# Larger score tiles, fewer spill copies and a new order of work in a two-layer encoder with a causal attention and experts

### What is the reference?

```python
x = relu(x.reshape(16, 375, 256) @ W1.T + b1) @ W2.T + b2
for l in range(2):
    h = ln(x, ln1_g[l], ln1_b[l])
    q, k, v = heads(h @ Wq[l].T + bq[l]), heads(h @ Wk[l].T + bk[l]), heads(h @ Wv[l].T + bv[l])
    x = x + merge(softmax(q @ k.T * 32 ** -0.5) @ v) @ Wo[l].T + bo[l]
    h = ln(x, ln2_g[l], ln2_b[l])
    x = x + relu(h @ Fw1[l].T + Fb1[l]) @ Fw2[l].T + Fb2[l]
q, k, v = split(layernorm(x) @ w_in.T)                 # 16 heads of 16
s = q @ k.T * 16 ** -0.5 + slope[head] * (key - query)   # -inf where key > query
x = x + merge(softmax(s) @ v) @ w_out.T
h = layernorm(x)
x = x + h + h @ expert_w[argmax(h @ gate_w.T)].T
```

### Which lines change?

The spill of each half of q and k writes its high and low part once each; before, the part that a fill needs twice was written twice. The columns of the q and k weights are put in another order on the host, so that the four heads of a group lie next to each other for each dimension, and a fill reads runs of four heads by all tokens. In the last attention the scores of four heads (first block of queries) or two heads (second block) share one bank of S; for these VectorE adds the mask to the diagonal blocks and then reduces, as two instructions; the third block stays one instruction per head. The plan goes through the blocks of queries first and the heads second, estimates transfers by their size and by one shared ring, estimates ScalarE by other constants, and orders the first loads anew.

```diff
+def together(p, i):
+    return (4, 2, 1)[i] if p == FIN else 1
 def act_us(n):
-    return .12 + n / 1200
+    return .145 + n / 1096
+LAND, KB_US = 1.0, 285
...
+        if eng == "sp":
+            s.lag = LAND + kb / KB_US + .5
...
-            add(("spill", J, m), "sp", 1.6, [("ql", J, m)], lag=3.0, drop=[("b", k)])
+            add(("spill", J, m), "sp", .95, [("ql", J, m)], kb=376, drop=[("b", k)])
...
-            for j in range(4):
-                for i in range(NT):
+            for i in range(NT):
+                w, n = together(p, i), TT * (i + 1) if fin else T
+                for j in range(0, 4, w):
...
-        begin["w", c] = {"W": -100, "0": -90, "1": begin[0, 6], "2": begin[1, 4]}.get(
-            name[0] if name[0] == "W" else name[-1], begin[1, 8])
+        begin["w", c] = {"W": -100, "qkv0": 1, "0": 12, "1": begin[0, 6], "2": begin[1, 4]}.get(
+            name[0] if name[0] == "W" else name if name == "qkv0" else name[-1], begin[1, 8])
+    begin["row", 0], begin["rank", 0], begin["ali", 0] = .5, begin[0, 3], begin[0, 5]
...
+            if e == "sp":
+                ring = max(ring, now + us + LAND) + s.kb / KB_US
+                lag = ring - now - us + .5
...
-        scr = [nc.dram_tensor(f"scr_{l}", [2, 3, 2, 128, TP], F32, kind="Internal").ap() for l in range(SCRATCH)]
+        scr = [nc.dram_tensor(f"scr_{l}", [2, 4, 128, TP], F32, kind="Internal").ap() for l in range(SCRATCH)]
...
-                    for r, part in enumerate((b_hi, b_lo, b_hi) if x == 0 else (b_hi, b_hi, b_lo)):
-                        sp.dma_start(to[half, r, x], part[n][:].bitcast(F32)).then_inc(sems[f"spilled{n}"], 16)
+                    for r, part in enumerate((b_hi, b_lo)):
+                        sp.dma_start(to[half, 2 * x + r], part[n][:].bitcast(F32)).then_inc(sems[f"spilled{n}"], 16)
...
-                    of = scr[(NB * J[0] + J[1]) % SCRATCH][half].rearrange("r x (j d) t -> r d (x j) t", j=4)
-                    for r in range(3):
-                        sp.dma_start(qk_st[n][d * r:d * r + d].rearrange("p x j t -> p (x j) t").bitcast(F32),
-                                     of[r, at:at + d]).then_inc(sems[f"st_in{n}"], 16)
+                    of = scr[(NB * J[0] + J[1]) % SCRATCH][half].rearrange("r (d j) t -> d r (j t)", j=4)
+                    for r, (q, k_) in enumerate(((0, 2), (1, 2), (0, 3))):
+                        sp.dma_start(qk_st[n][d * r:d * r + d].rearrange("p x j t -> p x (j t)").bitcast(F32),
+                                     of[at:at + d, q:k_ + 1:k_ - q]).then_inc(sems[f"st_in{n}"], 16)
...
-                    pe.matmul(bank(*k)[0:TT, 0:cols], q_st[n][0:MROW, j, TT * i:TT * i + TT],
-                              k_st[n][0:MROW, j, 0:cols], start=True, stop=True).then_inc(sems["s_full"], 1)
+                    w = together(p, i)
+                    for x in range(w):
+                        mm = pe.matmul(bank(*k)[0:TT, cols * x:cols * (x + 1)],
+                                       q_st[n][0:MROW, j + x, TT * i:TT * i + TT], k_st[n][0:MROW, j + x, 0:cols],
+                                       start=True, stop=True)
+                    mm.then_inc(sems["s_full"], 1)
...
+                    elif w > 1:
+                        cols = (TT * (i + 1) + 1) // 2 * 2
+                        src = bank("S", *at)[0:TT, 0:w * cols].rearrange("p (x n) -> p x n", x=w)
+                        own = src[:, :, TT * i:TT * i + TT]
+                        dve.tensor_tensor(own, own, mask[0:TT, None, T - TT:].to_broadcast([TT, w, TT]), ALU.add
+                                          ).then_inc(sems["s_max"], 1)
+                        dve.wait_ge(sems["s_max"], c["s_max"].after[at] - 1)
+                        dve.tensor_reduce(to, src[:, :, 0:TT * (i + 1)], AX.X, ALU.max, negate=True
+                                          ).then_inc(sems["s_max"], 1)
...
+    def by_four(a):
+        a = np.asarray(a)
+        return a.reshape(-1, 4, 32, *a.shape[1:]).swapaxes(1, 2).reshape(a.shape)
```

More of the change, by code:

```diff
@@ L110, in __init__, with add @@
         self.eng, self.us, self.lag, self.job, self.mode = eng, us, lag, job, mode
-        self.needs, self.behind, self.take, self.drop = [], [], [], []
+        self.needs, self.behind, self.take, self.drop, self.kb = [], [], [], [], 0
 def network():
     steps = {}
-    def add(key, eng, us, needs=(), behind=None, lag=None, take=(), drop=(), mode=None):
+    def add(key, eng, us, needs=(), behind=None, lag=None, take=(), drop=(), mode=None, kb=0):
         s = steps[key] = Step(eng, us, LAG[eng] if lag is None else lag, job, mode)
-        s.needs, s.take, s.drop = list(needs), list(take), list(drop)
+        s.needs, s.take, s.drop, s.kb = list(needs), list(take), list(drop), kb
+        if eng == "sp":
+            s.lag = LAND + kb / KB_US + .5
         s.behind = [] if behind is None else [behind]
         return key
+    for what, kb in (("row", 896), ("rank", 4), ("ali", 635)):
+        job = (what, 0)
+        add(job, "sp", .5, kb=kb)
     split = {}
@@ L128, in network @@
         rows, n = WAT[name][2], (kts[1] - kts[0]) * (cols[1] - cols[0])
-        add(("wl", c), "sp", .5, lag=2.2 + n * 512 / 180e3, take=[("pt", ("w", c))])
+        add(("wl", c), "sp", .5, kb=n * rows / 256, take=[("pt", ("w", c))])
         add(("wh", c), "act", .15 + n / 1200, [("wl", c)])
@@ L139, in network @@
             split[name].append(
-                add(("bd", c), "dve", .2 if f1 else .6, [("bm", c)],
+                add(("bd", c), "dve", .2 if f1 else .6, [("bm", c), ("row", 0)],
                     drop=[("bank", ("bm", c, 0))] + ([] if f1 else [("rt", ("lnb", c)), ("bank", ("bm", c, 1))])))
@@ L146, in network @@
         if p == 0:
-            add(("xin", J), "sp", .5, lag=3.0, take=[("h", (J, "x"))])
+            add(("xin", J), "sp", .5, kb=375, take=[("h", (J, "x"))])
             add(("xhi", J), "act", .75, [("xin", J)], take=[("a", (J, 0)), ("x", J)])
@@ L163, in network @@
                          drop=[("b", ("up", J, m)) for m in range(MT)] if i == NT - 1 else [])
-                x.append(add(("dn", J, i), "dve", dve_us(D), [k], drop=[("bank", k)]))
+                x.append(add(("dn", J, i), "dve", dve_us(D), [k, ("row", 0)], drop=[("bank", k)]))
         else:
-            x = [add(("xld", J), "sp", .5, [("xst", (p - 1, s))], lag=3.0, take=[("x", J)])] * NT
+            x = [add(("xld", J), "sp", .5, [("xst", (p - 1, s))], kb=384, take=[("x", J)])] * NT
         def norm(w, x):
@@ L209, in network @@
             U, half = (J, g), g * 2 // G
-            add(("fill", U), "sp", 2.0 if fin else 1.5, [("spill", J, half), ("spill", J, half + 2)],
-                ("fill", (J, g - 1)) if g else None, lag=3.5, take=[("qk", U)])
-            for j in range(4):
-                for i in range(NT):
-                    k = "S", U, j, i
[L215 to L219, removed]
+            add(("fill", U), "sp", 2.0 if fin else 1.4,
+                [("spill", J, half), ("spill", J, half + 2)] + [("ali", 0)] * fin,
+                ("fill", (J, g - 1)) if g else None, kb=600 if fin else 1128, take=[("qk", U)])
+            top = []
+            for i in range(NT):
+                w, n = together(p, i), TT * (i + 1) if fin else T
+                for j in range(0, 4, w):
+                    k = "S", U, j, i
+                    add(k, "pe", w * (pe_us(n) + .03), [("fill", U)], take=[("bank", k)])
+                    top.append(add(("mx", U, j, i), "dve", dve_us(w * n) + (.18 if w == 1 else .04 + dve_us(w * TT)) * fin, [k], drop=[("bank", k)]))
+            add(("nm", U), "pe", .35, top, take=[("bank", ("nm", U))])
             for r in range(2):
@@ L265, in network @@
                 x.append(add(("f2r", J, i), "dve", dve_us(D), [k, ("xb", J, 1)], drop=[("bank", k)]))
-            add(("xst", J), "sp", .5, x, lag=3.0, drop=[("x", J)])
+            add(("xst", J), "sp", .5, x, kb=384, drop=[("x", J)])
         else:
@@ L272, in network @@
             p1 = add(("gate", J), "pe", .35, [("sc", J)], take=[("bank", ("gate", J))], drop=[("rt", ("sc", J))])
-            add(("gt", J), "dve", 1.15, [("gate", J)], drop=[("bank", ("gate", J))])
+            add(("gt", J), "dve", 1.15, [("gate", J), ("rank", 0)], drop=[("bank", ("gate", J))])
             if sort:
-                add(("hst", J), "sp", .7, [("ln", J, 1, i) for i in range(NT)], lag=3.0, drop=[("h", (J, 1))])
-                add(("xst", J), "sp", 1.0, [("xb", J, 1), ("gt", J)], lag=3.0, drop=[("x", J)])
+                add(("hst", J), "sp", .95, [("ln", J, 1, i) for i in range(NT)], kb=375, drop=[("h", (J, 1))])
+                add(("xst", J), "sp", 1.4, [("xb", J, 1), ("gt", J)], kb=387, drop=[("x", J)])
                 continue
@@ L285, in network @@
                         steps["mo", J, i, e].behind.append(("mo", J, i, e - 1))
-            add(("xst", J), "sp", .5, [("mo", J, i, NE // 2 - 1) for i in range(NT)], lag=3.0, drop=[("x", J)])
```

(60 more changed lines are left out.)

### Where does the old version spend its time?

The page is one execution under the profiler, slowest core; times in us unless marked ns, Lnnn a source line. Parts: engine busy times, 40 slices in busy tenths (PEclk is TensorE's granted clock), DMA queues, the critical chain, the costliest instruction groups (busy, mean ns, idle before and its releaser), DMA issues.

```text
span 2320.6 us, 42351 instructions
## 1 busy us (share of the span) xinstructions
PE 2062.3 (89%) x15446; PEld 1524.1 (66%) x15446; DVE 1527.8 (66%) x4596; ACT 1190.2 (51%) x2668; POOL 633.1 (27%) x649
## 2 busy tenths in 40 slices
PE   4899999999998898899999779999999899886878
PEld 4877777776776566666666557666666666674656
DVE  5666776766777477666776567666666566773646
ACT  2356555554554565555655446556556555424341
POOL 3212232322221021121111122222222222245675
PEclk9899999999998898989999889999999999977999
DMA  3654536363654528545646466566566666535532
GB/s 112 190 131 114 153 85 158 88 174 101 167 156 142 129 88 215 153 136 145 162 127 180 97 156 154 116 127 127 117 130 136 118 121 117 105 91 116 130 113 66
DMA packets 199930, 304.19 MB, mean 131 GB/s; under 512 B 22638, under 2 KB 181103, under 8 KB 199531
## 3 DMA queue, kind: packets, MB, share of 16 engines
q1 hardware_dynamic: 190779, 276.36, 49.6%
q0 software_dynamic: 8944, 25.11, 3.8%
HBM read 164.47 MB, written 140.65 MB: 131 GB/s over the span
## 4 chain that ended last, share of the span: by engine, by line
PE 57%; DMA 18%; DVE 10%; issue 4%; SPq 4%; ACT 3%; POOL 3%; POOLq 0%; DVEq 0%; ACTq 0%
PE ps L955 23%; PE ps L1119 8%; DMA xres<-xkeep 8%; PE ps L1061 7%; PE ps L1089 7%; PE ps L1123 7%; DMA xkeep<-xres 2%; DMA scr<-b_lo 2%; DVE const L1563 2%; SPq L884 2%; PE ps L1030 2%; DVE ps L1567 2%; DMA qk_st<-ali 2%; DMA qk_st<-scr 1%; SPq L870 1%
## 5 line engine op out<-in xcount | busy, mean ns | idle before, releaser
L1340 ACT ACTIVATE stage<-ps 125x375 f32<-125x375 f32 (+1 forms) x1216 | 533.8, 505 | 302.8 <-PE ps L1089 290.1
L1061 PE MATMUL ps<-qk_st 96*125 96x376 f32 (+2 forms) x1536 | 450.1, 352 | 54.9 <-DVE const L1563 28.8
L1563 DVE TENSOR_REDUCE const<-ps 125x1 f32<-125x375 f32 x768 | 390.6, 541 | 134.7 <-PE ps L1061 130.9
L1567 DVE CUSTOM_DVE_ANT_0 ps<-ps,const 125x125 f32<-125x125 f32 (+2 forms) x768 | 309.4, 436 | 197.2 <-PE ps L1061 195.4
L1089 PE MATMUL ps<-qk_st 100*125 100x376 f32 (+2 forms) x1536 | 386.0, 340 | 8.6 <-ACT qk_st L1327 5.4
L1061 PEld LDWEIGHTS ps<-qk_st 96*125 96x125 f32 x1536 | 268.6, 195 | 170.5 <-issue 67.7
L1119 PE MATMUL ps<-stage,vs 125*32 125x375 f32 (+2 forms) x3072 | 301.3, 466 | 13.2 <-POOL stage L1814 8.4
L1089 PEld LDWEIGHTS ps<-qk_st 100*125 100x125 f32 x1536 | 251.2, 193 | 92.6 <-issue 40.6
L1123 PE MATMUL ps<-stage,const 125*32 125x375 f32 (+2 forms) x3072 | 289.4, 450 | 0.0
L1762 POOL TENSOR_TENSOR a_lo<-rt,a_hi 128x375 fp32r<-128x375 f32 x96 | 96.3, 1003 | 550.8 <-ACT a_hi L1278 550.6
L955 PE MATMUL ps<-w_hi,a_lo 128*125 128x256 f32 (+1 forms) x672 | 214.1, 319 | 24.0 <-DVE const L1563 17.4
(11 more groups left out here) (133 smaller groups left out, 3385.6 us busy)
## 6 DMA issues: line engine op xcount, KB each, us to landing
scr<-b_hi SPq DMA_DIRECT2D x384, 188.0 KB, 2.5
qk_st<-scr SPq DMA_DIRECT2D x192, 376.0 KB
scr<-b_lo SPq DMA_DIRECT2D x192, 188.0 KB, 2.7
qk_st<-scr SPq DMA_DIRECT2D x192, 188.0 KB
xkeep<-xres SPq DMA_DIRECT2D x32, 384.0 KB
xres<-xkeep SPq DMA_DIRECT2D x32, 384.0 KB, 7.2
hn<-xT_dram SPq DMA_DIRECT2D x16, 375.0 KB, 4.8
keep<-hn SPq DMA_DIRECT2D x12, 360.0 KB
```

The source lines that it names most:

```text
L1061: pe.matmul(bank(*k)[0:TT, 0:cols], q_st[n][0:MROW, j, TT * i:TT * i + TT], k_st[n][0:MROW, j, 0:cols], start=True, stop=True).then_inc(se ...
L1340: act.activation(pt[SLOT["pt", (U, kt)]][0:TT, j:j + w, q0:T], src[:, :, q0 % 2:q0 % 2 + T - q0], ACT.Exp, scale=SCALE[p]).then_inc(sems[" ...
L1563: dve.tensor_reduce(to, bank("S", *at)[0:TT, 0:T], AX.X, ALU.max, negate=True).then_inc(sems["s_max"], 1)
L1567: dve.tensor_tensor_reduce(out=bank("S", *at)[0:TT, 0:cols], in0=bank("S", *at)[0:TT, 0:cols], in1=mask[0:TT, T - cols:T], scale=-1.0, sca ...
```

### How fast was the old version?

| what | value |
|---|---|
| median of three runs | 2312.03 us (2311.97 to 2324.64) |
| profiled execution, its span | 2322.32 us, 2320.6 us |
| TensorE busy | 2062.3 us (89%) |
| VectorE, ScalarE, GpSimd busy | 1527.8, 1190.2, 633.1 us |
| granted TensorE clock, mean | 0.936 |
| SyncE's queue | 276.36 MB, 49.6% of 16 engines' span |
| load of x, issue to landing | 7.2 us median, 384 KB |

### What did the forecast say?

The prediction took TensorE's waits (82 us in the second layer, 71 us in the last attention) and its slow clock as the limit; 35 + 15 + 10 + 8 - 10 = 58 us of gain gave 2255 us, range 2205 to 2312 us.

### What happened to the run time?

Change in run time: -1.7%.

The new kernel takes 2276.62 us (2275.14 to 2280.61), the kernel before 2312.44 us beside it: a ratio of 0.983, with a 95% interval of 0.981 to 0.986. The change makes the kernel 1.7% faster, 36 us. The forecast was 2255 us, within 2205 to 2312 us. The profiled execution of the kernel before took 2322.32 us, 10 us above its median, so differences between the two profiles add up to 46 us and not to 36.

A forecast was written before the change was run, and what follows sets the result against it.

The forecast's parts named there:

- The gain from transfers: Second encoder layer: lighter spills and fills give back 35 us of TensorE's waits and 15 us of slow clock.
- 35 of waits: Second encoder layer: a third to a half of TensorE's 82 us of waits goes, about 35 us.
- 15 of slow clock: Second encoder layer: 15 us of slow clock comes back when TensorE pauses less.
- a shorter queue ahead of each load of x: Second encoder layer: fewer copies and longer runs shorten the queue before each load of x, 7.2 us in the median.
- VectorE's maxima: Last attention: maxima per group go from 7.0 us to about 6.3 us, with add and reduce as two instructions.
- 10 us from fewer handovers of S's banks: Last attention: only fewer handovers of S's two banks were counted as gain, about 10 us.
- 8 us at the start: Start of the kernel: weights for q, k and v come after the input, a gain of about 8 us.
- 10 us subtracted for the orders: Whole kernel: the new orders could not be costed, so 10 us of the gains was taken off.

### Why was the prediction right, and where its steps missed?

The main cause of the outcome is the lighter transfers: spills of q and k that write each part once, and fills that read them back in runs four times as long. Put alone into the kernel before, with every engine's order unchanged, they took it from 2318.05 to 2279.15 us (ratio 0.9845, interval 0.9805 to 0.9884); the new kernel stands at 0.983. Taken out of the new kernel, they left 2316.31 us (ratio 1.001) instead of 2276.62. So they are worth 39 us in the old order and 40 us in the new one. Everything else in the change, the new order of work and the shared banks, comes to nothing in sum.

**The gain from transfers, forecast as 50 us in the second layer (35 of waits, 15 of slow clock): right in kind, too large, and too narrowly placed.** Measured in the old order it is 39 us in all. The profiled runs differ by 44 us; of these, 27 us fall in the second layer, 9 ahead of it and 8 in the last attention. In the second layer 15 us are pauses, less than half of the 35, and 12 us shorter busy time at a clock of 0.94 instead of 0.92, near the 15. In the new order the same transfers gain 10, 14 and 18 us in the first three stages, so where they pay depends on the order. The saved third copy and the four times longer runs share it: 23 and 17 us, by putting the third copy back (2299.5 us) and then the short runs too (2316.3 us).

**The way it was said to come, a shorter queue ahead of each load of x: this step failed for the load itself.** With the new transfers alone a load of x still lands after 7.1 us (7.2 before), and VectorE still waits 99.5 us for loads (109.4 before). Loads kept their 17.4% of the chain of waits from 850 to 1250 us, so this share was no measure of what the bytes could give back there; the share of the spills fell from 9.5% to 4.4%. What got shorter lies ahead of fills and loads. SyncE waited 67.4 us for spills to land before it could issue the fills, and 30.4 us after; the spills of the second layer landed 1.4 us sooner (4.9 to 3.5 us on average). The stores of x that empty the buffers for the second layer's loads landed 0.4 us sooner (3.8 to 3.4). How much of the 39 us each of these ways carries stays open.

The Trainium skill, "DMA: Bandwidth & Descriptors", section "Anatomy of one DMA — SWDGE (gpsimd) path", says that DMA engines do not wait on semaphores and that any such wait is on the issuing sequencer, before dispatch. The trace agrees: these waits stand on SyncE's own record (67.4 us in 26 waits).

A write that nothing waits for costs time as well. With 192 idle writes of the same 188 KB behind the fills, the new kernel took 2306.7 us instead of 2276.6, and VectorE's waits for loads of x rose from 29.2 to 57.8 us. Yet a load still landed 5.4 us after its issue in the second layer; the store ahead of it landed after 4.9 us instead of 4.2, and SyncE issued the load 0.8 us after that instead of 0.2. So the loads do pay for more traffic, but through what stands ahead of them. Whether the bytes or SyncE's time to issue (417 us in the new kernel, 512 us with the idle writes) cost more was not separated. The longer runs, which took 17 us at the same bytes and issues, show that the load on the queue counts by itself.

The Trainium skill, "DMA: Bandwidth & Descriptors", section "Queues, rings and completion order", says that on each DMA engine descriptors are consumed in ring order, though a later one may finish its write before an earlier one. The stores of x in the run with idle writes agree (4.9 us instead of 4.2); the loads, at 5.4 us in both, do not show it.

**VectorE's maxima, forecast to fall from 7.0 to 6.3 us a group: wrong in both sizes and in the sign.** The sum took each read-back of the accumulator (142 ns) as time of its own. It overlaps the next instruction, as this stretch of the kernel before shows (start, duration, instruction):

```profile
1700.03 0.56 DVE L1567 CUSTOM_DVE_ANT_0 ps<-ps,const 125x375 f32<-125x375 f32 x1 [0.35 <-PE ps L1061]
1700.50 0.14 DVE L1567 DVE_READ_ACCUMULATOR2_ANT const<- 125x1 f32 x1
1700.50 0.59 DVE L1567 CUSTOM_DVE_ANT_0 ps<-ps,const 125x375 f32<-125x375 f32 x1
```

The second head starts at 1700.50 us together with the read-back of the first. All maxima of the last attention kept VectorE busy for 335.6 us before, 5.2 us for each of the 64 groups. In the new kernel the add (97.4 us), reduce (130.3 us) and one instruction per head (149.6 us) come to at most 377 us, 5.9 us a group; VectorE's busy time rose by 49 us.

**10 us from fewer handovers of S's banks: no fixed worth.** There was little to save: among the waits of TensorE's matmuls in the last attention of the kernel before, none is for a bank of S (the weight loads, which run beside the matmuls, show 10.3 us in 22 waits). The wait for VectorE there was for the maxima themselves, when they are turned into rows (1406 to 1994 us; who waited for whom, total us, times, longest):

```profile
PE ps L1076 <- DVE const L1567: 26.4, 16, 4.5
```

In the last attention of the new kernel (1347 to 1928 us) that wait is 5.1 us, but score matmuls now wait 4.3 us for a bank, and normalised x and the rows of the position bias are waited for instead:

```profile
PE ps L1044 <- DVE hn L1539: 19.6, 5, 4.1
PE ps L1077 <- DMA qk_st<-ali: 14.6, 21, 1.8
PE ps L1094 <- DVE const L1594: 5.1, 9, 0.9
PE ps L1077 <- DVE const L1591: 4.3, 4, 1.6
```

With the new estimates the kernel takes 2323 us without shared banks and 2277 us with them; with the old estimates and the new transfers 2279 us without and 2321 us with them. The same change takes 46 us off under one plan and adds 42 us under the other.

**8 us at the start, by asking for the weights of q, k and v after the input: nearly right.** The first projection matmul starts at 20.92 us instead of 27.83. Against the kernel before with the new transfers alone, the stage up to the first load of x for the second layer is 5.9 us shorter.

**10 us subtracted for the orders, which could not be costed: that it cancelled the 10 us for the banks came out by luck.** Apart from the start, order and sharing together lose 3 us, but either one alone loses over 40 us with the new transfers in place. In the kernel with all of the change, against the one with the new transfers alone, the new order and sharing gain 6 us in the first stage and 18 us in the second layer, lose 1 us in the last attention, and give back 20 us at the end. From the load for sorting to the end, in the kernel before:

```profile
1994.00:2320.00 326.00, 256.23 (x1743) 190.97 (x1735) 200.75 (x617) 109.47 (x229) 172.25 (x176) 0.87 0.41 100
```

and in the new kernel:

```profile
1928.00:2274.00 346.00, 269.25 (x1637) 201.34 (x1625) 207.44 (x501) 103.80 (x216) 168.68 (x172) 0.79 0.35 91
```

So the forecast gain of 57 us came out as 36 us. The transfers gave 39 instead of 50, the start 6 of its 8, the banks no gain that holds from one plan to another, and what the orders gained before the end was given back there. That the time lay in the range is owed to the right main cause, to a range of 107 us, and to luck with the plan, whose two halves would each have taken it out of the range alone (2323 and 2321 us).

### What carries over to other kernels?

A transfer that had only been written for convenience is not free in a queue that is half busy (42 to 47% of 16 engines' span): 192 copies of 188 KB cost 23 us in 2300 ahead of the fills that waited for them, and 30 us behind the fills, where nothing waited for them. When order and transfers change together, hold the order and change the transfers: that pair of runs settled the cause, where the shares of the chain of waits had pointed at loads of x, which the lighter transfers left at 17.4%. The plan drawn up greedily from estimates moved by over 40 us, once up and once down, when the shared banks were put in, so a feature tested through a new plan measures the plan with it.

### What did the runs show of the hardware?

The read-back of VectorE's accumulator (142 ns) starts together with the next instruction when that one is ready (both at 1700.50 us). One instruction per head for the add and the maximum took 5.2 us a group; with two instructions over two or four heads in a bank for two of the three blocks it took 5.9 us. In the new order, with three copies in every spill, fills in runs of 6016 bytes in place of 1504 took the queue's share from 48.3% to 45.9% at the same 275 MB, and the kernel from 2316 to 2300 us.
